# Attention weights turned by DMA as int16 instead of by TensorE as f16

**Trace summary.** How to read it: one execution, slowest core, us unless ns; L and a number is a source line. 1 busy time by engine, 2 the same in 40 slices (tenths; PEclk the granted TensorE clock), 3 DMA queues, 4 the chain that set the end, 5 groups by cost and what they waited for, 6 DMA issues and landing times.

```text
span 1035.0 us, 18358 instructions
## 1 busy us (share of the span) xinstructions
PE 647.6 (63%) x5416; PEld 358.9 (35%) x5416; DVE 740.0 (71%) x1451; ACT 560.7 (54%) x1179; POOL 539.8 (52%) x793
## 2 busy tenths in 40 slices
PE   1336777204776777844576776855477777845887
PEld 0113454102334444412233444423133445423333
DVE  6376987796558897696576887598485987698124
ACT  3166886423578776513378876532368876441330
POOL 5243766463457565644255665465156766474231
PEclk9675987656898889976798877976798977976898
DMA  8800000101000000102000000102000000000001
GB/s 231 190 1 1 2 2 0 41 0 41 1 1 2 2 1 1 41 10 75 1 1 1 2 2 1 39 3 72 10 1 1 3 1 1 1 0 21 21 1 41
DMA packets 11927, 22.42 MB, mean 22 GB/s; under 512 B 1088, under 2 KB 2496, under 8 KB 11840
## 3 DMA queue, kind: packets, MB, share of 16 engines
q1 hardware_dynamic: 7056, 12.86, 3.6%
q0 software_dynamic: 2480, 4.33, 2.4%
q10 hardware_dynamic: 2304, 4.20, 1.1%
HBM read 21.51 MB, written 4.19 MB: 25 GB/s over the span
## 4 chain that ended last, share of the span: by engine, by line
DVE 26%; issue 26%; PE 25%; POOL 13%; ACT 8%; DMA 1%; ACTq 1%; DVEq 1%; POOLq 0%; SPq 0%
PE bank L984 8%; DVE neg_max L1134 5%; PE turn_bank L855 4%; DVE wide L1141 4%; PE bank L921 2%; POOL wide L441 2%; PE turn_bank L860 2%; PE bank L998 2%; POOL arena L445 2%; PE score_bank L838 2%; DVE wide L1113 2%; DVE raw_max L1105 1%; POOL arena L451 1%; POOL wide L380 1%; ACT wide L608 1%
## 5 line engine op out<-in xcount | busy, mean ns | idle before, releaser
L608 ACT ACTIVATE wide<-score_bank,exp_bias,sc 128x512 f32<-128x512 f32 x256 | 199.6, 780 | 42.5 <-POOL exp_bias L387 31.2
L380 POOL TENSOR_SCALAR wide<-wide 128x512 f16<-128x512 f32 x256 | 163.0, 637 | 66.4 <-PE turn_bank L860 23.6
L1134 DVE TENSOR_REDUCE neg_max<-score_bank 128x1 f32<-128x512 f32 x256 | 173.1, 680 | 26.5 <-PE score_bank L838 25.7
L855 PE MATMUL turn_bank<-ident,wide 128*128 128x128 f16 x1024 | 121.7, 253 | 87.6 <-ACT rows L616 80.9
L855 PEld LDWEIGHTS turn_bank<-ident,wide 128*128 128x128 f16 x1024 | 76.8, 112 | 172.4 <-ACT rows L616 90.9
L1141 DVE TENSOR_SCALAR wide<-turn_bank 128x512 f16<-128x512 f16 x256 | 106.7, 417 | 33.9 <-PE turn_bank L860 31.8
L998 PE MATMUL bank<-dT,hT 128*128 128x512 f16 x352 | 84.7, 405 | 47.1 <-DVE o_tile L1376 37.2
L984 PE MATMUL bank<-x2T,gT 128*128 128x512 f16 x352 | 91.4, 407 | 10.3 <-ACT arena L668 4.3
L860 PE MATMUL turn_bank<-v_pair,wide 128*128 128x32 f16 x2048 | 96.5, 182 | 0.0
L493 POOL TENSOR_TENSOR hT<-o_tile,hT 128x512 f16<-128x512 f32 x44 | 51.5, 1171 | 78.2 <-ACT hT L727 78.2
L984 PE MATMUL bank<-x2T,uT 128*128 128x512 f16 x352 | 85.2, 386 | 7.1 <-DVE o_tile L1367 7.1
(11 more groups left out here) (163 smaller groups left out, 1449.7 us busy)
## 6 DMA issues: line engine op xcount, KB each, us to landing
x_in<-x SPq DMA_DIRECT2D x4, 1024.0 KB, 5.3
arena<-wT SPq DMA_DIRECT2D x4, 1024.0 KB, 10.8
vT<-ctxT SPq DMA_DIRECT2D x4, 1024.0 KB, 5.3
out<-o_tile ACTq DMA_DIRECT2D x16, 256.0 KB, 2.0
gT<-gateT POOLq DMA_DIRECT2D x1, 1408.0 KB, 10.4
uT<-upT POOLq DMA_DIRECT2D x1, 1408.0 KB, 19.0
dT<-downT POOLq DMA_DIRECT2D x1, 1408.0 KB, 30.2
ds<-down_s SPq DMA_DIRECT2D x1, 256.0 KB, 13.8
```

Of the source, the lines that this page charges most:

```text
L380: g.tensor_scalar(w_int[:, k % 4, :], e_row[:, k % 2, :], QMAX, ROUND16, ALU.mult, ALU.add).then_inc(weights_rounded, 1)
L608: a.activation(e_row[:, k % 2, :], score_bank[:, k % 4, :], ACT.Exp, bias=exp_bias[:, k % 4:k % 4 + 1], scale=sc[:, at], accum_out=e_sum[: ...
L855: last = te.transpose(turn16[:, r, c * P:(c + 1) * P], w_int[:, k % 4, c * P:(c + 1) * P], ident16[:])
L1134: v.tensor_reduce(neg_max[:, k % 4:k % 4 + 1], score_bank[:, k % 4, :], AX.X, ALU.max, negate=True).then_inc(max_done, 1)
```

**Old kernel.**

| what | value |
|---|---|
| time, three runs | 1040.39, 1032.44, 1040.66 us |
| profiled execution, span (its own time) | 1035.0 us |
| busy: TensorE matmul, VectorE, ScalarE, GpSimd | 647.6, 740.0, 560.7, 539.8 us |
| mean granted TensorE clock | 0.807 of full speed |
| GpSimd bias of a unit (line 387) | 199 ns |
| ScalarE read of its accumulator, after each exponential | 191 ns |
| exponentials of the four batches | 64 each, the first at 91.7 us, the last at 874.8 us |
| a matmul with the values (line 860), eight a unit | 182 ns; eight spaced over 0.42 us |

**Reference program.**

```python
def act_quant(x):
    scale = 127.0 / jnp.clip(jnp.max(jnp.abs(x), axis=-1, keepdims=True), EPS)
    q = jnp.clip(jnp.round(x * scale), -128.0, 127.0) / scale
    return x + jax.lax.stop_gradient(q - x)
...
xq = act_quant(x)
q = act_quant(heads(bit_linear(xq, Wq)))
k = act_quant(heads(bit_linear(xq, Wk)))
v = act_quant(heads(bit_linear(xq, Wv)))
scores = jnp.einsum('bhtd,bhsd->bhts', q, k) * (1.0 / math.sqrt(D))
w = act_quant(jax.nn.softmax(scores, axis=-1))
y = act_quant(jnp.einsum('bhts,bhsd->bhtd', w, v))
y = y.transpose(0, 2, 1, 3).reshape(B, T, C)
y = act_quant(bit_linear(y, Wp))
...
x = _layernorm(x + _L0_attn_ref(x, Wq, Wk, Wv, Wp), axis=-1)
x = _layernorm(x + _L0_xattn_ref(4, 512, 512, w, u, x, ctx_2048), axis=-1)
x = _layernorm(x + _L0_ffn_ref(x, ...), axis=-1)
```

**Modification.** The bias gets ln 127 added, so that the exponential is 127 times as large, and ScalarE writes it as int16 in place of f32. A DMA transpose on SyncE's queue turns the 128x512 int16 tile in four blocks of 128x128 from one SBUF buffer to another. GpSimd copies the turned tile, int16 to f16, 3 slots after the exponential's. TensorE's transposes and VectorE's subtraction are gone, with the wait semaphores of both; TensorE multiplies with the values 4 slots after the scores, and ScalarE copies y 5 slots after them, at the head of its slot. The written, the turned and the converted weights have four buffers each. The loops over batches and tiles are written out on all engines. The value's scale leaves out a factor of 1/127.

```diff
@@ -19,11 +20,14 @@
 NI = INTER // P
 PAIRS = H // 2
 UNITS = NT * H
-T_LAG, V_LAG = 4, 6
+T_LAG, V_LAG = 4, 5
 QMAX = 127.0
 EPS = 1e-5
 ROUND = 1.5 * 2.0 ** 23
-ROUND16 = 1024.0
+LOG_QMAX = log(QMAX)
+VALUE_UNIT = 1.0
+SLOTS = 4
+C_LAG = 3
 KV_RANGE = 32.0
 Y_RANGE = 256.0
 X_RANGE = 1024.0
...
@@ -112,9 +116,9 @@
         kv_step = sb("kv_step", [P, 2 * H])
         wide = sb("wide", [P, 6, C])
         scaled = wide[:].rearrange("p (s w) c -> p s (w c)", s=2)
-        e_row = wide[:, 0:2, :]
-        w_int = wide[:, 2:4, :].bitcast(F16).rearrange("p a (s c) -> p (a s) c", s=2)
-        wT_int = wide[:, 4, :].bitcast(F16).rearrange("p (s c) -> p s c", s=2)
+        w_int = wide[:, 0:2, :].bitcast(I16).rearrange("p a (s c) -> p (a s) c", s=2)
+        w_turned = wide[:, 2:4, :].bitcast(I16).rearrange("p a (s c) -> p (a s) c", s=2)
+        wT_int = wide[:, 4:6, :].bitcast(F16).rearrange("p a (s c) -> p (a s) c", s=2)
         kv_val = arena[:, 10:12, :].rearrange("p k c -> p (k c)")
         q_int = arena[:, 8:10, :].bitcast(F16)
         k_pair = sb("k_pair", [P, 2, H, 2, HD], F16)
...
@@ -250,6 +253,7 @@
         w_loaded = [sem(f"w_loaded{i}") for i in range(4)]
         ffn_loaded = [sem(f"ffn_loaded{i}") for i in range(3)]
         out_stored = [sem(f"out_stored{i}") for i in range(2)]
+        weights_turned = [sem(f"weights_turned{i}") for i in range(SLOTS)]
 
         xd = x.rearrange("b (t p) c -> p (b t) c", p=P)
         od = out.rearrange("b (t p) c -> p (b t) c", p=P)
...
@@ -301,15 +305,21 @@
                 sp.dma_start(staged(m), wd[:, m, :, :]).then_inc(w_loaded[m], 16)
             sp.dma_start(vT[:], cd[:, 0:NC, :]).then_inc(ctx_loaded, 16)
 
-            with sp.Fori(1, B) as b:
-
-                if due(b * NT):
-                    sp.wait_ge(x1_ready, b * NT)
-                sp.dma_start(x_in[:], xd[:, bass.ds(b * NT, NT), :]).then_inc(x_loaded, 16)
-
-                if due(b * NT):
-                    sp.wait_ge(wkvT_done, b * NT)
-                sp.dma_start(vT[:], cd[:, bass.ds(b * NC, NC), :]).then_inc(ctx_loaded, 16)
+            def turn_weights(n):
+                sp.wait_ge(exp_done, n + 1)
+                if n >= SLOTS:
+                    sp.wait_ge(weights_cast, n - SLOTS + 1)
+                sp.dma_start_transpose(w_turned[:, n % SLOTS, :].rearrange("p (c q) -> p c q", q=P),
+                                       w_int[:, n % SLOTS, :]).then_inc(weights_turned[n % SLOTS], 16)
+
+            for b in range(B):
+                for i in range(UNITS):
+                    turn_weights(b * UNITS + i)
+                if b + 1 < B:
+                    sp.wait_ge(x1_ready, (b + 1) * NT)
+                    sp.dma_start(x_in[:], xd[:, bass.ds((b + 1) * NT, NT), :]).then_inc(x_loaded, 16)
+                    sp.wait_ge(wkvT_done, (b + 1) * NT)
+                    sp.dma_start(vT[:], cd[:, bass.ds((b + 1) * NC, NC), :]).then_inc(ctx_loaded, 16)
 
         @block.gpsimd
         def _(pool):
...
@@ -370,37 +380,36 @@
                         last.then_inc(kv_ready, 1)
                 ffn_slice(b - 1, SLICES_A - 1)
 
-            def unit(b, i):
+            def cast_weights(b, i):
                 k = ring(i)
-                pool.wait_ge(exp_done, number(b, i) + 1)
-
-                if due(turn_number(b, i) - 3):
-                    pool.wait_ge(turned, turn_number(b, i) - 3)
+                pool.wait_ge(weights_turned[k % SLOTS], (slot_turns(b, i) + 1) * 16)
+                if due(number(b, i) - SLOTS + 1):
+                    pool.wait_ge(weighed, number(b, i) - SLOTS + 1)
                 apart(pool, pool_passed)
-                g.tensor_scalar(w_int[:, k % 4, :], e_row[:, k % 2, :], QMAX, ROUND16, ALU.mult,
-                                ALU.add).then_inc(weights_rounded, 1)
+                g.tensor_copy(wT_int[:, k % SLOTS, :], w_turned[:, k % SLOTS, :]).then_inc(weights_cast, 1)
 
             def row_bias(b, i):
                 k = ring(i)
 
                 pool.wait_ge(max_done, number(b, i) + 1)
-                g.tensor_tensor(exp_bias[:, k % 4:k % 4 + 1], neg_max[:, k % 4:k % 4 + 1], sc[:, bass.ds(unit_index(i), 1)],
-                                ALU.mult).then_inc(bias_done, 1)
+                g.tensor_scalar(exp_bias[:, k % 4:k % 4 + 1], neg_max[:, k % 4:k % 4 + 1], sc[:, bass.ds(unit_index(i), 1)],
+                                LOG_QMAX, ALU.mult, ALU.add).then_inc(bias_done, 1)
 
             def slot(b, i):
                 row_bias(b, i)
-                if not (isinstance(i, int) and i == 0):
-                    unit(b, before(i, 1))
+                if not (isinstance(i, int) and i < C_LAG):
+                    cast_weights(b, before(i, C_LAG))
                 project(b, tile_of(i) - 1, ring(i))
                 project(b, tile_of(i) - 2, H + ring(i))
 
             def attention(b):
                 for i in range(2 * H):
                     slot(b, i)
-                with pool.Fori(2, NT) as t:
+                for t in range(2, NT):
                     for i in range(H):
                         slot(b, Unit(t, i))
-                unit(b, UNITS - 1)
+                for i in range(UNITS - C_LAG, UNITS):
+                    cast_weights(b, i)
                 add_x(b, 0)
                 add_x(b, 1)
                 root(0, b * 2 * NT, 0)
...
@@ -603,31 +612,29 @@
                 k = ring(i)
                 at = bass.ds(unit_index(i), 1)
                 act.wait_ge(bias_done, number(b, i) + 1)
-                if due(number(b, i) - 1):
-                    act.wait_ge(weights_rounded, number(b, i) - 1)
-                a.activation(e_row[:, k % 2, :], score_bank[:, k % 4, :], ACT.Exp, bias=exp_bias[:, k % 4:k % 4 + 1],
+                if due(number(b, i) - 3):
+                    act.wait_ge(weights_turned[k % SLOTS], slot_turns(b, i) * 16)
+                a.activation(w_int[:, k % 4, :], score_bank[:, k % 4, :], ACT.Exp, bias=exp_bias[:, k % 4:k % 4 + 1],
                              scale=sc[:, at], accum_out=e_sum[:, at]).then_inc(exp_done, 1)
 
             def copy_y(b, i):
 
-                act.wait_ge(turned, turn_number(b, i) + 3)
-                if not (isinstance(i, int) and i >= UNITS - 2):
-                    act.wait_ge(turned_copied, number(b, i) + 3)
+                act.wait_ge(weighed, number(b, i) + 1)
                 a.copy(y_raw[:, bass.ds(unit_index(i), 1), :].rearrange("p a d -> p (a d)"),
-                       turn_bank[:, ring(i) % 2, C // 2:C // 2 + HD]).then_inc(y_copied, 1)
+                       turn_bank[:, ring(i) % 2, 0:HD]).then_inc(y_copied, 1)
 
             def slot(b, i):
+                if not (isinstance(i, int) and i < V_LAG):
+                    copy_y(b, before(i, V_LAG))
                 project(b, tile_of(i) - 1, ring(i))
                 project(b, tile_of(i) - 2, H + ring(i))
-                if not (isinstance(i, int) and i < V_LAG):
-                    copy_y(b, before(i, V_LAG))
                 unit(b, i)
 
             def attention(b):
                 for i in range(2 * H):
                     slot(b, i)
                 a.preload_act_table(ACT.Exp)
-                with act.Fori(2, NT) as t:
+                for t in range(2, NT):
                     for i in range(H):
                         slot(b, Unit(t, i))
                 for i in range(UNITS - V_LAG, UNITS):
...
@@ -838,34 +845,24 @@
                 te.matmul(score_bank[:, k % 4, :], q[:, bass.ds(pair * T + tile_of(i) * P, P)], kT[:, pair, :],
                           start=True, stop=True).then_inc(scores_done, 1)
 
-            def turn(b, i):
-
-                k = ring(i)
-                r = k % 2
-                has_w = not (isinstance(i, int) and i >= UNITS)
-                has_v = not (isinstance(i, int) and i < 2)
-
-                if due(number(b, i) - 3):
-                    pe.wait_ge(y_copied, number(b, i) - 3)
+            def weigh(b, i):
+                r = ring(i) % 2
+                head = ring(i)
+
                 if due(number(b, i) - 1):
-                    pe.wait_ge(turned_copied, number(b, i) - 1)
-                if has_w:
-                    pe.wait_ge(weights_rounded, number(b, i) + 1)
-                    for c in range(NT):
-                        last = te.transpose(turn16[:, r, c * P:(c + 1) * P], w_int[:, k % 4, c * P:(c + 1) * P], ident16[:])
-                if has_v:
-                    head = ring(before(i, 2))
-                    for c in range(NT):
-                        for half in range(2):
-                            last = te.matmul(turn_bank[:, r, C // 2:C // 2 + HD], wT_int[:, r, c * P:(c + 1) * P],
-                                             v_pair[:, c, head, half, :],
-                                             start=(c == 0 and half == 0), stop=(c == NT - 1 and half == 1))
-                last.then_inc(turned, 1)
+                    pe.wait_ge(y_copied, number(b, i) - 1)
+                pe.wait_ge(weights_cast, number(b, i) + 1)
```

(49 more changed lines are left out.)

**Estimate beforehand.** No engine alone but handing over between engines bounds attention: five units take L + 4.0 us, so L of 3 to 4 costs 256 units 20 to 70 us, plus some 2 us per stretch tail. Forecast 1080 us, range 1000 to 1225.

**After the run.** Slower: a run takes 6.5% more time than it did.

The changed kernel took 1104.78 us (median of four runs, 1102.94 to 1105.71) against 1038.81 us for the kernel before, timed again beside it. The ratio is 1.065, with a 95% interval from 1.060 to 1.070: 66 us slower.

The account below looks back on a forecast made before the run.

Parts of the forecast that it names:

- no relief comes from what was removed: Attention units: four TensorE transposes (4 x 253 ns) and a 417 ns VectorE copy go, neither on the engine nearest its limit.
- one more transpose at each stretch's end: Tail of each of the four attention stretches: one transpose more, some 2 us each.
- a loop of five units: Attention, TensorE weighs unit n, then scores unit n+5: five units take at least L + 4.0, 1.40 to 1.60 us each.
- second formula, (L + 2.0)/4: Attention, loop closed by GpSimd's order: four units take at least L + 2.0 us, L being issue to landing.
- the queue as a risk: Attention: should the one DMA queue deliver a transpose only every 2 us, the cost would be 174 us.
- the written-out loops: Loops over batches and tiles on all engines: writing them out was priced at nothing.
- The rival of the clock: Follow-up theory, not in the prediction: TensorE without its transposes is granted a lower clock in attention; no chance given.

**Why the prediction was right on the time and partly wrong on the reason.**

The forecast was 1080 us, from 1000 to 1225, with slower as the likeliest; the kernel took 1104.78 us, against 1038.81 before.

**Right: no relief comes from what was removed.** The prediction said that four TensorE transposes and a 0.42 us VectorE copy a unit are taken off engines that do not set the rate. The changed kernel with the value matmuls one slot later and the DMA left out (so that the weights stay unturned) took 1023.78 us, 1.297 us a unit; the old kernel with nothing but its loops written out took 1021.51 us and 1.304 us a unit. Those removals bought nothing that shows. Whether a small gain was eaten by the lower clock (0.54 against 0.86 of full speed, from 92 to 140 us) or by GpSimd's bias, which takes 289 ns with ln 127 added and took 199 ns before, was not separated.

**Right: the loss is in the attention, in loops that tie the units to one another.** The four stretches from a batch's first to its last exponential grew from 337.9 to 399.3 us, 61 of the 66 us. The prediction's 8 us for one more transpose at each stretch's end were not isolated.

**Wrong: which loop, and the size of the DMA's latency.** The prediction had TensorE's order close a loop of five units with the DMA in it. The sum was (L + 4.0)/5 us a unit, with L, from issue to landing, estimated at 3 to 4 us, which gave 1.40 to 1.60. The transposes landed in 2.4 us at the median (2.6 us on average, up to 4.4). By the prediction's own formula that is 1.28 us a unit (1.33 with the average), faster than the 1.341 of before. That the number came out near the truth was luck: an oversized latency stood in for a loop that the prediction did not see.

**The main cause is a closed loop of two slots, made by moving GpSimd's step later, and beside it the way through the DMA; either alone holds the rate near 1.5 us a unit.**

- The loop of order has two slots, that is two rounds of each engine's fixed order, and no DMA in it. With the DMA left out and all else kept, the kernel still took 1079.51 us, 1.494 us a unit. GpSimd does the bias of the newest unit first and then converts the unit three slots older, in the slot before TensorE needs it: scores, maximum, bias, conversion, value matmuls, scores two units on. Where no projection step stands in it, it takes 2.71 us for two units, 1.36 us each; the 1.494 are an average over all units, with projection work of the earlier tile between many of them. In the old kernel with written-out loops, GpSimd's rounding put three slots behind instead of one, and no transpose by DMA, cost 75 us (1021.51 to 1096.51 us). So order alone can cost as much as the whole change; the sizes are not to be set equal, since that circle holds four TensorE transposes, 0.58 us, which the changed kernel has not. Before, the rounding was one slot behind while TensorE took it four slots behind, so the same circle was four slots long.
- The way through the DMA: an exponential must be turned (2.4 us) and converted before GpSimd gives the bias of the fourth unit after it. The plain sum, (0.97 + 2.4 + 0.61 + 0.27)/4 = 1.06 us a unit without handovers, looks harmless, as the prediction's second formula, (L + 2.0)/4, did at 1.1. But with the value matmuls moved a slot later, which makes the loop of order three slots long, the kernel still took 1070.65 us, and leaving the DMA out there brought 47 us more. Which part of the DMA's way costs this was not isolated, since leaving it out takes away landing and queue alike. The trace of the kernel at 1070.65 us shows three things that the plain sum lacks. First, 64 conversions waited for a landing, 59.7 us in all, 34.1 us of it for transposes that landed more than 2.8 us after their issue, as 46 of the 256 did, and 10.0 us before the first unit of each batch. Second, SyncE's queue began no transpose less than 1.28 us after the one before and was often behind (179 of 255 began within 0.11 us of the end of the one before), while without the DMA a quarter of the exponentials followed the one before within 1.03 us. Third, projection steps stand in the loop. The prediction had named the queue as a risk, at a transpose every 2 us.

Against 1023.78 us with neither, the order loop alone costs 56 us (1079.51, the DMA left out), the DMA alone 47 us (1070.65, the value matmuls a slot later), and both together 81 us (1104.78), less than the sum of 103: they overlap.

The Trainium skill, "DMA: Bandwidth & Descriptors", in "Anatomy of one DMA", gives a fixed cost of about 2.0 us and bytes over 436e9 for the data, a fit for DMAs issued by GpSimd. For 128 KB, as an estimate from that page, it comes to 2.3 us. The trace agrees at the median, with 2.4 us for transposes on SyncE's queue; the 46 that took over 2.8 us it does not cover.

**Wrong: the written-out loops were priced at nothing.** The old kernel with its loops written out and nothing else took 1021.51 us, 0.984 of before (0.980 to 0.989). If the writing out is worth as much in the changed kernel, the visible 66 us are a loss of about 83 us less a gain of 17; that was not tried. Within the attention it saved 9.4 us; the profile counts 18358 instructions before and 15889 with the loops written out. What in the loops cost the time was not isolated.

**The rival of the clock is not the cause.** The granted clock from 92 to 140 us fell from 0.86 to 0.50, that is from mostly the 2.4 GHz level to the 1.2 GHz level, and a unit's scores took 0.56 us on average instead of 0.45. With transposes of the identity added where TensorE waits, the clock rose to 0.68 and the time fell by 9 us only. The changed kernel without the DMA and with the value matmuls a slot later is as fast as the written-out old one although its clock is 0.54 there. How much of the loops' own length is the low clock's was not separated.

**What to carry to other kernels.**

When a step is moved later in one engine's fixed order, write down the circle it closes in slots, not only in buffers: if its producer runs it k slots behind and its consumer takes it k + 1 slots behind, and both do the newest unit's step first, the circle is two slots long, and the rate is bound by everything in it over two units, however many buffers there are. One slot more between them makes it three, which brought 34 us here with the DMA in place and 56 us without it. Look for every such circle before pricing the slow new operation, and test two suspected causes singly and together: here the single removals brought 34 and 25 us, and both together 81. Control a bundled change for its side edits: writing out the loops alone was worth 17 us in the old kernel.

**What was not expected of the hardware.**

- A DMA transpose of 128x512 int16 from one SBUF buffer to another held SyncE's queue for 1.19 us at the median and landed after 2.4 us, but 19 of the 256 held it for 1.6 to 2.4 us, and 46 landed more than 2.8 us after their issue, up to 4.4 us. Most of the late ones came in pairs, mostly ten to thirteen transposes apart; why was not found out. The view by line of the transposes in the kernel after:

```profile
L312 SPq DMA_TRANSPOSE wide<-wide x256: 1188/1194/2418, 92.8 to 942.0; - x128
...
DMA to landing us min/median/max: 2.4/2.4/4.4
```

  The Trainium skill, "VectorE: DVE Perf Modes", section on the three transpose paths, gives 1309 ns for one 128x128 block by DMA. Here four such blocks in one transpose landed in 2.4 us, less than twice that figure.
- The transposes took half of the DMA engines' time (share 0.51 from 92 to 140 us, against 0.01 before) while moving 88 GB/s.
- The loops of the hardware were not free: the same work took 1.6% less time with them written out.
